# First attention of a two-layer transformer kernel: new placing of projections, folded weights, norms, divisions and transposes over the 32 steps of a sequence

**Profiler page.** The page is one execution under the profiler, slowest core; times in us unless marked ns, Lnnn a source line. Parts: engine busy times, 40 slices in busy tenths (PEclk is TensorE's granted clock), DMA queues, the critical chain, the costliest instruction groups (busy, mean ns, idle before and its releaser), DMA issues.

```text
span 4663.2 us, 137146 instructions
## 1 busy us (share of the span) xinstructions
PE 4116.5 (88%) x44560; PEld 2887.4 (62%) x44560; DVE 3604.9 (77%) x7019; ACT 3155.3 (68%) x10869; POOL 2412.0 (52%) x2203
## 2 busy tenths in 40 slices
PE   7888888888989899899888988998889999989997
PEld 5666666665666566666666666666666666666664
DVE  5656666667888888788878878888888888878885
ACT  4555555555867677677767777776767777777775
POOL 2000000005766666666666666666666666666663
PEclk9999999998999999999999999999999999999998
DMA  2111111112222232222322223222232222322222
GB/s 37 60 49 45 47 43 60 60 44 53 64 57 58 67 83 64 57 58 61 92 62 59 58 59 92 64 60 58 59 92 64 59 61 59 93 63 56 59 60 69
DMA packets 218326, 287.43 MB, mean 62 GB/s; under 512 B 70356, under 2 KB 88146, under 8 KB 217810
## 3 DMA queue, kind: packets, MB, share of 16 engines
q1 hardware_dynamic: 204754, 254.52, 22.0%
q0 software_dynamic: 13056, 25.17, 1.9%
HBM read 48.79 MB, written 29.36 MB: 17 GB/s over the span
## 4 chain that ended last, share of the span: by engine, by line
PE 46%; issue 29%; DVE 12%; ACT 7%; POOL 4%; DVEq 1%; DMA 1%; SPq 0%; ACTq 0%; POOLq 0%
PE pj L395 6%; PE px L693 6%; PE po L639 5%; PE pj L397 5%; PE pj L396 5%; PE ps L610 5%; PE po L715 3%; DVE rot L962 3%; PE pt L621 3%; DVE n L973 2%; PE po L703 2%; PE ps L606 2%; PE po L710 2%; DVE xn L1055 1%; ACT hidden L1338 1%
## 5 line engine op out<-in xcount | busy, mean ns | idle before, releaser
L1419 POOL TENSOR_TENSOR qkn<-qkn,rot 128x512 f32<-128x512 f32 x768 | 980.4, 1277 | 526.3 <-DVE rot L962 513.2
L1429 POOL TENSOR_TENSOR qkn<-qkn,rn 128x512 f32<-128x512 f32 x768 | 816.4, 1081 | 268.6 <-ACT rn L1276 268.6
L1324 ACT ACTIVATE pp<-ps,nm 128x64 f32<-128x64 f32 x3072 | 919.1, 309 | 34.2 <-DVE nm L983 33.6
L395 PE MATMUL pj<-w_hl,x_lo 128*128 128x512 f32 x1600 | 890.9, 557 | 39.3 <-DVE rot L962 27.5
L961 DVE TENSOR_TENSOR qkn<-pj,tab_c 128x512 f32<-128x512 f32 x768 | 526.3, 685 | 182.6 <-ACT sq L1264 171.6
L397 PE MATMUL pj<-w_hl,x_hi 128*128 128x512 f32 x1600 | 646.1, 404 | 0.0
L396 PE MATMUL pj<-w_hl,x_hi 128*128 128x512 f32 x1600 | 644.2, 403 | 0.0
L1324 ACT ACTIVATION_READ_ACCUMULATOR pp<-ps,nm 128x1 f32 x3072 | 628.9, 205 | 0.0
L1436 POOL TENSOR_TENSOR pp<-pp,ri 128x512 f32<-128x512 f32 x384 | 402.8, 1049 | 428.7 <-DVE ri L991 402.2
L1264 ACT ACTIVATE sq<-pj 128x512 f32<-128x512 f32 x768 | 460.9, 600 | 202.7 <-PE pj L397 192.8
L1288 ACT ACTIVATE k_bd<-px 64x512 f32<-64x512 f32 x384 | 226.9, 591 | 483.8 <-PE px L693 483.3
(11 more groups left out here) (133 smaller groups left out, 7473.9 us busy)
## 6 DMA issues: line engine op xcount, KB each, us to landing
vw<-qv SPq DMA_DIRECT2D x3072, 64.0 KB, 2.0
wsplit<-w_hl SPq DMA_DIRECT2D x48, 512.0 KB, 3.1
w_hl<-wsplit POOLq DMA_DIRECT2D x48, 512.0 KB, 4.9
raw<-in_Wqkv SPq DMA_DIRECT2D x24, 256.0 KB, 2.7
sq<-in_Wqkv SPq DMA_DIRECT2D x6, 512.0 KB, 4.0
w_ffn<-in_Wo SPq DMA_DIRECT2D x6, 512.0 KB, 5.2
x_tok<-in_x SPq DMA_DIRECT2D x8, 256.0 KB, 4.6
x<-xin SPq DMA_DIRECT2D x8, 256.0 KB, 2.2
```

Of the source, the lines that this page charges most:

```text
L395: pe.matmul(bank, a_lo, b_hi, start=True, stop=False)
L1324: m = act.activation(v[:, h], ps[i % 2][:, h * D:(h + 1) * D].rearrange("p (f k) -> p f k", f=2), ACT.Exp, bias=nm[:, i % 2, h:h + 1], acc ...
L1419: pool.tensor_tensor(v, v, rot[:, k], ALU.add).then_inc(S["added"], 1)
L1429: pool.tensor_tensor(v, v, rn[:, t, lo:lo + 8].unsqueeze(2).to_broadcast([P, 8, D]), ALU.mult).then_inc((S["q_normed"], S["k_normed"])[k], 1)
```

**Timings so far.**

| | us |
|---|---|
| time, median of 3 (lowest to highest) | 4689.31 (4686.93 to 4691.54) |
| time of the profiled execution | 4664.91 |
| its span in the profile | 4663.2 |

**Computes.**

```python
# 16 heads of 64, causal; x is (8, 512, 128)
x = x + causal_attention(layernorm(x), qkv_w, qkv_b) @ out_w + out_b
# then, on layernorm(x), six layers of
x = local_attention(shift(x), Wqkv[i], q_scale[i], k_scale[i], Wo[i]) + x   # l2norm, rotary, window 32
x = ffn(shift(x), ln_g[i], ln_b[i], W1[i], b1[i], W2[i], b2[i]) + x
```

**Patch.** Q and K chunks are projected one at a time, each in a step of its own table. Folded chunks move from steps 14, 15, 18, 19 to 17, 19, 23, 27 and are split one step later, at the end of VectorE's step. Pair `p` is divided in step `p`, behind the copy of pair `p - 1`; TensorE transposes pair `p - 1` right behind the scores of `p`, one half ahead of weighing V and one half behind it. The query tiles of a pair of heads run 0, 2, 1, 3. The load of the next sequence is issued earlier in the SyncE queue. The amount of arithmetic stays as it was.

```diff
-QK_A_AT = {0: 1, 5: 2, 9: 3, 13: 4, 17: 5, 21: 6, 24: 7}
-V_A_AT = {1: (0, 1), 2: (2,), 3: (3,)}
-OUT_A_AT = {3: (0, 1, 2, 3), 4: (4, 5, 6, 7)}
-TURN_V_AT = {10: 0, 11: 1}
-FOLD_AT = {14: 0, 15: 1, 18: 2, 19: 3}
-FOLD_COPY_AT = {11: 0, 12: 1}
-FOLD_SPLIT_AT = {15: 0, 16: 1, 19: 2, 20: 3}
+Q_A_AT = {2: 1, 5: 2, 7: 3, 11: 4, 15: 5, 19: 6, 21: 7}
+K_A_AT = {0: 1, 6: 2, 9: 3, 11: 4, 14: 5, 18: 6, 22: 7}
+V_A_AT = {1: (0, 1), 2: (2,), 4: (3,)}
+OUT_A_AT = {2: (0, 1), 3: (2, 3, 4, 5), 5: (6, 7)}
+TURN_V_AT = {13: 0, 15: 1}
+FOLD_AT = {17: 0, 19: 1, 23: 2, 27: 3}
...
         def pair_tile(p):
 
-            return p // QTILES, (0, 1, 3, 2)[p % QTILES]
...
-                def exchange_x(b):
+                def load_x(b):
 
                     sp.wait_ge(S["x_turned"], b)
                     sp.dma_start(x_tok[:], T["x"][bass.ds(b, 1)].rearrange("o (t p) e -> p (o t) e", p=P)).then_inc(S["x_in"], 16)
+
+                def store_x1(b):
 
                     sp.wait_ge(S["x1_sum"], b)
                     sp.dma_start(T["x1"][bass.ds(b - 1, 1)].rearrange("o e s -> e (o s)"), xin[:]).then_inc(S["x1_stored"], 16)
...
+                    load_x(l + 2)
...
                 with sp.Fori(2, BATCH - 1) as b:
-                    exchange_x(b)
+                    store_x1(b)
                     split_layer(b - 1)
-                exchange_x(BATCH - 1)
...
-            def turn_x(b):
+            def turn_x(b, fold=False):
 
                 pe.wait_ge(S["x_in"], b * 16 + 16)
-                if not first(b):
+                if fold:
+                    pe.wait_ge(S["vo_split"], b * 4 - 5)
+                elif not first(b):
 
                     pe.wait_ge(S["aq_out"], b * PAIRS)
...
-            def project_qk_a(b, c, fold=False):
+            def project_q_a(b, c, before=False, fold=False):
 
                 if first(b) and c == 1:
 
                     pe.wait_ge(S["w_split"], W_CHUNKS)
                 if c == 0:
                     pe.wait_ge(S["ln_done"], b + 1)
-                elif c == 2:
-                    pe.wait_ge(S["av_out"], (b + 1) * (2 * QTILES) - 1)
-                elif c == 3 and not first(b):
+                elif c in (1, 2):
+                    pe.wait_ge(S["av_out"], b * (2 * QTILES) + 2 * c + 3)
+                elif c == 3 and before:
                     pe.wait_ge(S["ln_centred"], ln_second(b - 1) + 1)
-                elif c == 4 and fold:
+                elif c == 5 and fold:
                     pe.wait_ge(S["v_kept"], b * 2 - 1)
-                elif c in (5, 6) and fold:
-                    pe.wait_ge(S["vo_split"], b * 4 + 2 * c - 13)
+                elif c == 6 and fold:
+                    pe.wait_ge(S["vo_split"], b * 4 - 3)
                 else:
                     pe.wait_ge(S["aq_out"], b * PAIRS + c)
                 product(pj[0][:], w_part(c * P, P), x_part(0, SEQ)).then_inc(S["aq_mm"], 1)
...
+
+            def project_k_a(b, c, before=False, fold=False):
+
+                if first(b) and c == 1:
+                    pe.wait_ge(S["w_split"], W_CHUNKS)
+                if c == 0:
+                    pe.wait_ge(S["ln_done"], b + 1)
+                    if fold:
+                        pe.wait_ge(S["vo_split"], b * 4 - 4)
+                elif c == 2:
                     pe.wait_ge(S["av_out"], (b + 1) * (2 * QTILES))
-                elif c == 3 and not first(b):
+                elif c == 4 and before:
                     pe.wait_ge(S["ln_log"], ln_second(b - 1) + 1)
-                elif c == 4 and fold:
+                elif c == 6 and fold:
                     pe.wait_ge(S["v_kept"], b * 2)
-                elif c in (5, 6) and fold:
-                    pe.wait_ge(S["vo_split"], b * 4 + 2 * c - 12)
-                elif c > 0:
+                elif c == 7 and fold:
+                    pe.wait_ge(S["vo_split"], b * 4 - 2)
+                else:
                     pe.wait_ge(S["ak_out"], b * PAIRS + c)
                 product(pj[1][:], w_part(INNER + c * P, P), x_part(0, SEQ)).then_inc(S["ak_mm"], 1)
...
-                pe.wait_ge((S["aq_out"], S["ak_out"])[j], b * PAIRS + 4)
...
-                pe.wait_ge(S["wo_in"], b * 16)
-                pe.wait_ge(S["v_kept"], b * 2)
-                pe.wait_ge((S["aq_out"], S["ak_out"])[c % 2], b * PAIRS + 5 + c // 2)
+                if c == 0:
+                    pe.wait_ge(S["wo_in"], b * 16)
+                    pe.wait_ge(S["v_kept"], b * 2)
+                if c == 3:
+                    pe.wait_ge(S["ln_centred"], ln_first(b + 1) + 1)
+                else:
+                    pe.wait_ge((S["aq_out"], S["ak_out"])[c % 2], b * PAIRS + 6 + c)
...
 
                 for g in range(2):
                     if t == 0:
-                        pe.wait_ge(S["aq_out"] if g == 0 else S["ak_out"], b * PAIRS + 2)
+                        pe.wait_ge((S["aq_out"], S["ak_out"])[g], b * PAIRS + 1 + g)
+                    elif t == 3 and g == 0:
+                        pe.wait_ge(S["aq_out"], b * PAIRS + 2)
                     else:
                         pe.wait_ge(S["av_out"], b * (2 * QTILES) + 2 * t + g - 1)
...
-            def turn_a(b, p):
+            def turn_a(b, p, r):
                 qt = pair_tile(p)[1]
-                for r in range(2):
-
-                    pe.wait_ge(S["a_norm"], b * A_HEADS + 2 * p + r + 1)
-                    if not (first(b) and p == 0):
-                        pe.wait_ge((S["a_pt_even"], S["a_pt_odd"])[r], b * A_PAIRS + p)
-                    for kt in range(qt + 1):
-                        m = pe.transpose(pturn[r][:, kt * P:(kt + 1) * P], prob_a[:, 2 * (p % 2) + r, kt * P:(kt + 1) * P], identf[:])
-                    m.then_inc(S["a_turned"], 1)
+                pe.wait_ge(S["a_norm"], b * A_HEADS + 2 * p + r + 1)
+                if not (first(b) and p == 0):
+                    pe.wait_ge((S["a_pt_even"], S["a_pt_odd"])[r], b * A_PAIRS + p)
+                for kt in range(qt + 1):
+                    m = pe.transpose(pturn[r][:, kt * P:(kt + 1) * P], prob_a[:, 2 * (p % 2) + r, kt * P:(kt + 1) * P], identf[:])
+                m.then_inc(S["a_turned"], 1)
...
 
                 for p in range(A_PAIRS):
                     score_a(b, p)
+                    if p >= 1 or before:
+                        turn_a(*at_a(b, p - 1), 0)
                     if p >= 2 or before:
                         weigh_a(*at_a(b, p - 2))
+                    if p >= 1 or before:
+                        turn_a(*at_a(b, p - 1), 1)
                     for t in V_A_AT.get(p, ()):
                         project_v_a(b, t)
-                    if p in QK_A_AT:
-                        project_qk_a(b, QK_A_AT[p], fold)
-                    if fold and p in TURN_V_AT:
-                        turn_v_weights(b, TURN_V_AT[p])
-                    if fold and p in FOLD_AT:
-                        fold_weights(b, FOLD_AT[p])
                     if before:
                         for c in OUT_A_AT.get(p, ()):
                             project_out_a(b - 1, c)
@@ -558,31 +575,40 @@
                             pe.wait_ge(S["aq_out"], b * PAIRS + 3)
                             pe.wait_ge(S["x1_sum"], b)
                             mean(pj[0], ln_second(b - 1))
-                        if p == 7:
-                            pe.wait_ge(S["ak_out"], b * PAIRS + 3)
+                        if p == 10:
+                            pe.wait_ge(S["ak_out"], b * PAIRS + 4)
                             variance(pj[1], ln_second(b - 1))
+                    if fold and p in TURN_V_AT:
+                        turn_v_weights(b, TURN_V_AT[p])
+                    if fold and p in FOLD_AT:
+                        fold_weights(b, FOLD_AT[p])
+                    if p in Q_A_AT:
+                        project_q_a(b, Q_A_AT[p], before, fold)
+                    if p in K_A_AT:
+                        project_k_a(b, K_A_AT[p], before, fold)
                     if after:
                         if p == 25:
-                            turn_x(b + 1)
+                            turn_x(b + 1, fold)
                         if p == 26:
                             x_mean(b + 1)
                         if p == 28:
                             variance(pj[0], ln_first(b + 1))
                         if p == 30:
-                            project_qk_a(b + 1, 0)
-                    if p >= 1 or before:
-                        turn_a(*at_a(b, p - 1))
+                            project_q_a(b + 1, 0)
+                            project_k_a(b + 1, 0, fold=fold)
...
                 for p in range(A_PAIRS):
-                    if p >= 1 or before:
-                        divide_a(*at_a(b, p - 1), 0)
-                        divide_a(*at_a(b, p - 1), 1)
                     row_max_a(b, p, 0)
                     row_max_a(b, p, 1)
-                    if fold and p in FOLD_SPLIT_AT:
-                        split_folded(b, FOLD_SPLIT_AT[p])
+                    if p >= 1 or before:
```

(80 more changed lines are left out.)

**Forecast.** No engine is full; the ring between TensorE, VectorE and ScalarE bounds the first attention, with a stall on a store. Savings of 42 + 10 + 45 = 97 us take 4689 to 4592 us, range 4550 to 4640.

**Effect.** Run time went down by 1.6%.

| | before | after |
|---|---|---|
| time, median (lowest to highest), us | 4688.12 (4678.56 to 4691.54), 4 runs | 4610.03 (4607.18 to 4617.76), 4 runs |
| ratio to before, 95% interval | | 0.9839 (0.9820 to 0.9858) |
| time of the profiled execution, its span, us | 4664.91, 4663.2 | 4607.18, 4605.5 |
| PE, DVE, ACT, POOL busy, us | 4116.5, 3604.9, 3155.3, 2412.0 | 4159.3, 3615.4, 3162.0, 2411.3 |

Ratios leave out executions that ran over 1.5% longer than the fastest of the same kernel, medians do not, so the two can differ where a kernel's executions scatter. The profiled execution of the kernel before is not one of the four timed ones; it was 23 us under their median, that of the kernel after 3 us under its own.

What follows compares the result with a forecast made beforehand.

Steps and rivals of the forecast that it cites:

- No engine full, the ring of the three engines and a stall on a store bound the first attention: First attention: TensorE, VectorE and ScalarE wait on each other; about 120 us of TensorE idle from 200 to 1050 us.
- The ring, 45 us: First attention: earlier maxima and copies ahead of weighing V save 45 us of 70 us of waits over eight sequences.
- The store stall, 42 us: First attention: two to four steps between splits of folded chunks cover the store, saving 7 us in each of six sequences.
- The clock, 10 us for the matmuls behind the stall: First attention: matmuls behind the long store stall ran slower; without it another 10 us are saved.
- Work behind the first attention is unchanged: Behind the first attention: work stays as it was, with no saving or loss counted there.
- The strongest way to the other side: Before the scores: TensorE waits 0.6 us more for exponentials in 256 steps, 150 us, giving 4742 us; chance of slower 0.06.

**Why the prediction was right on the time, and where a step of it failed.**

The change took 4610.03 us for 4688.12 (ratio 0.9839, 0.9820 to 0.9858); forecast were 4592 us and a range of 4550 to 4640. The main cause of the gain is that TensorE, VectorE and ScalarE hold each other up less in the first attention, and no longer wait there for a store: the six layers behind it start 99.1 us earlier (1079.6 for 1178.7 us). Some of that is lost again in the layers, where the profile after shows more fetches of instructions at their loop's edge.

**No engine full, the ring of the three engines and a stall on a store bound the first attention: right.** TensorE's idle time ahead of weighing V fell from 64.6 us (200 to 1050 us) to 4.3 us (200 to 980 us), that ahead of the scores from 54.6 to 24.7 us.

**The ring, 45 us: the size is right inside the whole change, not for the order alone.** The forecast was that maxima right behind the scores, and copies well ahead of weighing V, save 45 us. With the old order put back inside the changed kernel the layers start 41.3 us later, and the ratio goes from 0.9839 to 0.9927, another 41 us. Put alone into the kernel before, the new order took the idle time ahead of weighing V from 64.6 to 4.6 us, as forecast, but brought the layers forward by only 18.2 us: VectorE's wait for the store grew to 42.7 us from 200 to 980 us, and TensorE now stood 34.5 us ahead of the projections behind it. With the splits spaced as well, at 15, 17, 20, 22, the gain at the layers' start was 10.8 us, less than either edit gave alone, with 20.6 us of waits for the store and stretches of 20.5 us at half clock; the figures of both kernels come from their longest execution. So the order needs more of the change than splits spaced that far to be worth its size, and which part it needs (splits further apart, single projections) was not tried.

**The store stall, 42 us: mechanism right, size not reached by the spacing alone.** The forecast was that splits of folded weights two steps apart or more take away 7 us in each of six sequences. In the change VectorE's wait for the store is gone. With the splits alone spaced, at 15, 17, 20, 22, the layers started 31.0 us earlier, stall and clock together, and the ratio was 0.9950, 23 us; splits spaced this little left 8.5 us of the wait. The whole change spaces them further, and what that alone is worth was not tried. Other parts of the change have no term in the sum: with the old tile order put back the layers start 13.3 us later, though the time by its ratio is the same (0.9839), and single projections, moved norms and the earlier load of the next sequence were not tried by themselves. These effects overlap and do not add.

**The clock, 10 us for the matmuls behind the stall: right in kind, and near in size by an estimate.** In the kernel before the same run of TensorE's instructions follows the long stop of 5.51 us and the short one of 1.41 us. Its last lines in the two places:

```profile
621.35 0.44 PE L527 MATMUL po<-qkn,k_bd 128*64 128x128 f32 x4
...
636.58 0.44 PE L527 MATMUL po<-qkn,k_bd 128*64 128x128 f32 x4 [0.22 <-issue]
```

From 614.63 us, at a granted clock of 0.50, it took 6.7 us to get there, and from 632.46 us, at 1.00, 4.1 us. That is 2.6 us a sequence and some 16 us in six, an estimate from this one sequence. TensorE's mean granted clock from 14 to 820 us rose from 0.95 to 0.98. What a longer half-clock stretch can go with was seen with the spaced splits and the new order together in the kernel before: loop sequences of 135.6 to 137.8 us where 20.5 us ran at half clock, beside 126.9 and 131.9 us in two that had no such stretch. The Trainium skill, "TensorE: Matmul & The Clock Gate", Part 1, says that a gate lets the array run at 1.2 or 2.4 GHz by how busy it has lately been; the trace agrees on two levels, with eight small matmuls of a fold at 2.07 us in that stretch and 1.16 us outside one. But the profile has TensorE busy for 19.00 of 19 us in that stretch (604 to 623 us) at a granted clock of 0.50, so what held the clock down there stays open.

**"Work behind the first attention is unchanged": the step that failed.** Its code is unchanged, its time is not: from the first to the last variance the layers took 3449.7 us before and 3488.1 us after in the profiled executions, 38.4 us more. By the medians about 21 us of the 99 are lost, as the profiled execution of the kernel before was itself 23 us under its median; this takes the first attention to last the same in every execution, which was not measured. TensorE stalls at the edge of the layers' loop in some of its 48 items and not in others, 36 of them before and 42 after, 4.4 us on average after, and such an item mostly takes 73 to 76 us instead of 68.7 us. Six more at 4.8 us each are some 29 of the 38.4 us, by an estimate; how much their number varies between executions of one kernel was not seen. Nearly every stalled item after brings nine instruction packets of 16.4 KB. So what the change moved there is the place or the timing of the layers' code, not its work. A kernel with 248 idle instructions ahead of TensorE's program, and otherwise the same as the changed one, shows how much hangs on this. It fetched 160 packets for 384 from 1200 to 4500 us and had 17 stalled items for 42; its start was 20.2 us later and its layers 119.5 us shorter, in the shortest of its four executions, of which the longest took 70 us more. Its ratio was 0.9689 for 0.9839, nearly as much again as the whole change. And with only the two edits, spaced folds and new order, in the kernel before, the median was 4537.45 us (ratio 0.9622, and 0.9714 by the medians), though its layers started 88 us later than the change's: it had 17 stalled items. The Trainium skill, "Advanced Engine Details and Errata", ISA Cache, gives TensorE 128 KB of instruction cache in lines of 16 KB, 256 instructions. The trace agrees on the line: a packet has 16.4 KB, and a pad of 248 instructions moved the second stop of a stalled item by eight, as it would with lines of 256. The loop is not too long to stay on the chip: the trace records 1,641 instructions of TensorE in an item, and the padded kernel ran from 1700 to 2600 us without one packet.

What stays open: why some items of one execution fetch and others do not, and which places of the code are good ones. The three kernels whose second stop falls behind all 32 score matmuls had 17, 17 and 27 stalled items; the five where it falls among them had 33 to 44 (33 and 36 where it falls behind 16, 42 and 44 behind 28, 44 behind 12). That speaks for the place of the code; but the pad also started everything 20 us later, and only one length was tried.

**The strongest way to the other side**, 0.6 us more of waiting for exponentials before the scores in each step, which would have made the kernel slower, did not happen: TensorE's wait ahead of the scores for exponentials went from 40.1 us (200 to 1050 us) to 11.3 us (200 to 980 us).

So the total came out within 18 us of the forecast partly by luck. The first attention gained 99 us where 97 were forecast, but the sum named only some of the parts of the change, and those it named gave 31.0 and 18.2 us when tried alone; and the layers gave about 21 us back where nothing was forecast.

**What to carry to other kernels.**

Split the time of a change at a mark between the part that was changed and the part that was not, and compare the halves before believing the total: here the better first attention (layers start at 1079.6 us) and the better total (4537.45 us, layers start at 1167.9 us) were different kernels. In a ring of three engines, let each engine first do what the next one waits for, and what only has to be done by the next step after it; but look where a stall from outside the ring, like a store that a staging buffer waits for, will stand in the new order: alone it gave 18 us, as the stall only moved to the projections behind it, and in the whole change, where the stall was gone, it was worth 41 us. Where a loop's edge shows idle time that only "issue" ends, count the instruction packets, and try a pad or a shorter body.

**What the runs showed of the hardware that was not expected.**

A long loop on TensorE can be in either of two conditions at its edge. In one it fetches nothing and does not stop: the padded kernel ran so from 1700 to 2600 us, some thirteen items. In the other it fetches and stops twice. A few items lie between, with three packets and no stop (8 of 47 in the kernel before). In the kernel after, in an item that fetched (TensorE's timeline; idle time in brackets):

```profile
2093.62 0.40 PE L632 MATMUL ps<-band,identb 128*32 128x512 bf16 x4 [2.65 <-issue]
...
2096.60 0.64 PE L636 MATMUL ps<-k_bd,qv 128*32 128x128 f32 x4 [1.72 <-issue]
```

4.4 us of stall, and behind it 3 to 7 us at half clock, make some 5 us an item: with 25 stalled items fewer the layers were 119.5 us shorter, 4.8 us each. The same program, with the same data, can differ by nearly 100 us between executions: the kernel with spaced folds and the new order alone ran in 4466.38 to 4564.92 us, while the kernels with 42 or 44 stalled items stay within 11 us. That this scatter is the number of stalled items is likely but not shown, as each kernel was profiled once.
